# Early sort steps of the router spread over more places: 18, 10 and 12 instead of 28 and 12

## The diff under test

Only place numbers change. Router groups 0 to 5 stand from 225 on at a pitch of 6.2 (before: from 230 at 5.8), and the transposes ahead of the sort at 253 (before 257). Of half 0's first 40 sort steps, 18 stand from 255 on at a pitch of 2.2 (before: 28 from 258.5 at 1.35), 10 from 298.5 on at 0.7, and 12 from 314.5 on at 0.5 (before: 12 from 302 at 0.8). Every item gets 0.4 more at the end. The last router group's items stand at 306 to 314 in both.

```diff
--- before.py
+++ after.py
@@ -324,12 +324,13 @@
     def routing():
         o = [(0, "RW")]
         for n in range(8):
-            p = 216 + (14 + 5.8 * n if n < 6 else 54 if n == 6 else 90)
+            p = 216 + (9 + 6.2 * n if n < 6 else 54 if n == 6 else 90)
             o += [(p, "RA", n), (p + 2.5, "RB", n), (p + 4, "RT", n, 0), (p + 4.5, "RT", n, 1), (p + 6, "RC", n), (p + 8, "RD", n)]
-        o += [(216 + 41, "SP", 0)]
+        o += [(216 + 37, "SP", 0)]
         ex = [(lv, k) for lv in range(10) for k in range(lv + 1)]
-        o += [(216 + 42.5 + 1.35 * n, "SX", 0) + x for n, x in enumerate(ex[:28])]
-        o += [(216 + 86 + 0.8 * n, "SX", 0) + x for n, x in enumerate(ex[28:SORT_EARLY])]
+        o += [(216 + 39 + 2.2 * n, "SX", 0) + x for n, x in enumerate(ex[:18])]
+        o += [(216 + 82.5 + 0.7 * n, "SX", 0) + x for n, x in enumerate(ex[18:28])]
+        o += [(216 + 98.5 + 0.5 * n, "SX", 0) + x for n, x in enumerate(ex[28:SORT_EARLY])]
 
         o += [(216 + 13 + 7 * n, "W1", n) for n in range(4)] + [(296.5 + 1.6 * n, "W1", 4 + n) for n in range(8)]
         o += [(295.5 + 0.62 * n, "EP", n) for n in range(TAIL)]
```

## What the kernel has to compute

```python
x = x + tanh(g_xattn[0]) * _L0_xattn_ref(ctx_768, _layernorm(x), mask, ...)   # 4 batches, 4 heads
x = x + tanh(g_ffn[0]) * _L0_ffn_ref(_layernorm(x), ...)

# in _L0_ffn_ref:
router_scores = softmax(xt @ Wr + br, axis=-1)          # 4096 tokens x 64 experts
order = argsort(-router_scores, axis=0)                 # every expert's scores sorted over all tokens
sorted_vals = take_along_axis(router_scores, order, axis=0)
group_score = sorted_vals.reshape(Tq, 64, 64).sum(axis=1)
_, top_flat = top_k(group_score.reshape(-1), budget)    # the best groups stay, the others become 0
...
fs = fs / (fs.sum(axis=-1, keepdims=True) + 1e-06)
up, gate = xt @ Wup + bup, xt @ Wgate + bgate           # every expert on every token
out = sum_e (silu(up) * gate * fs) @ Wdown + fs @ bdown
```

## Baseline

| | before |
|---|---|
| median of 3 runs | 2268.28 us (2256.2 to 2270.6) |
| profiled execution | 2256.28 us, span 2254.4 us |
| PE busy (share of span) | 2023.0 us (90%) |
| DVE busy | 1685.6 us (75%) |
| ACT busy | 1221.1 us (54%) |
| POOL busy | 670.6 us (30%) |
| chain that ended last, by engine | PE 58%, DVE 22%, ACT 11%, POOL 3% |
| 128x512 f32 DVE TENSOR_TENSOR, line 1011 (+7 forms) | 991 in 713.0 us, mean 752 ns |

### One profiled run, no edit

One profiled execution on the slowest core, in us unless ns is written; L12 is line 12 of the kernel. 1 busy time (PEld: TensorE's weight loads), 2 busy tenths in 40 slices (PEclk: granted clock), 3 DMA queues, 4 the chain that ended last, 5 costly groups with the idle time before them and its releaser, 6 DMA issues.

```text
span 2254.4 us, 39228 instructions
## 1 busy us (share of the span) xinstructions
PE 2023.0 (90%) x14922; PEld 1244.4 (55%) x14922; DVE 1685.6 (75%) x2819; ACT 1221.1 (54%) x2884; POOL 670.6 (30%) x520
## 2 busy tenths in 40 slices
PE   7797888888876899999989999999999988799796
PEld 3454555555544444444456666666666656577543
DVE  5887687776879799857067777777777767677698
ACT  2456877768765566555523333333333366677585
POOL 0305878767875531000000000000000013244353
PEclk7898999999987899999999999999999999899997
DMA  4231000000100465554586666666666660000002
GB/s 121 77 103 55 2 2 1 2 1 3 30 11 1 166 231 235 211 206 174 214 228 200 205 189 194 205 191 197 206 189 199 201 200 1 1 1 2 1 1 75
DMA packets 134331, 255.34 MB, mean 113 GB/s; under 512 B 17868, under 2 KB 62785, under 8 KB 134017
## 3 DMA queue, kind: packets, MB, share of 16 engines
q1 hardware_dynamic: 113616, 185.05, 27.6%
q10 hardware_dynamic: 20529, 67.79, 7.6%
HBM read 169.28 MB, written 82.44 MB: 112 GB/s over the span
## 4 chain that ended last, share of the span: by engine, by line
PE 58%; DVE 22%; ACT 11%; POOL 3%; issue 3%; DMA 2%; SPq 1%; ACTq 0%; DVEq 0%; POOLq 0%
PE ps L489 55%; DVE arena L1011 8%; DVE arena L1020 6%; ACT arena L1962 5%; DVE arena L1014 4%; ACT arena L1712 3%; PE ps L497 3%; DVE arena L1017 2%; DVE arena L1027 1%; POOL arena L2066 1%; POOL arena L2027 1%; ACT arena L1970 1%; SPq L2157 1%; DMA arena<-share_scratch 1%; DMA arena<-in_Wk 1%
## 5 line engine op out<-in xcount | busy, mean ns | idle before, releaser
L489 PE MATMUL ps<-arena 128*128 128x512 f16 (+12 forms) x13708 | 1901.8, 296 | 139.2 <-ACT arena L1712 30.8
L489 PEld LDWEIGHTS ps<-arena 128*128 128x128 f16 (+7 forms) x13708 | 1106.6, 101 | 851.2 <-issue 113.8
L1011 DVE TENSOR_TENSOR arena<-arena 128x512 f32<-128x512 f32 (+7 forms) x991 | 713.0, 752 | 146.5 <-ACT arena L1920 92.4
L1712 ACT ACTIVATE arena<-ps,arena 128x512 f32<-128x512 f32 (+3 forms) x512 | 342.1, 686 | 192.9 <-PE ps L489 159.3
L1011 DVE TENSOR_TENSOR arena<-ps,arena 128x512 f16<-128x512 f32 (+11 forms) x440 | 238.5, 567 | 233.2 <-ACT arena L1716 91.2
L2027 POOL TENSOR_TENSOR arena<-arena 128x4 f32<-128x4 f32 (+3 forms) x50 | 83.8, 1676 | 1099.0 <-DVE arena L1014 1097.7
L1920 ACT CAST arena<-arena 128x512 f16<-128x512 f32 x256 | 158.2, 618 | 435.6 <-DVE arena L1011 428.2
L2066 POOL TENSOR_TENSOR arena<-arena 128x512 f16<-128x512 f32 (+1 forms) x288 | 351.1, 1240 | 74.5 <-ACT arena L1712 73.2
L1712 ACT ACTIVATE arena<-ps 128x512 f16<-128x512 f32 (+1 forms) x512 | 275.3, 609 | 86.2 <-PE ps L489 80.4
L497 PE MATMUL ps<-arena 128*128 128x128 f32 (+4 forms) x1214 | 190.7, 286 | 87.4 <-DVE arena L1011 29.2
L1017 DVE SCALAR_TENSOR_TENSOR arena<-ps,arena 128x512 f32<-128x512 f32 (+5 forms) x270 | 185.1, 688 | 104.7 <-PE ps L489 78.4
(11 more groups left out here) (81 smaller groups left out, 459.2 us busy)
## 6 DMA issues: line engine op xcount, KB each, us to landing
wide_scratch<-arena ACTq DMA_DIRECT2D x128, 512.0 KB, 2.6
arena<-share_scratch SPq DMA_DIRECT2D x512, 128.0 KB, 3.8
arena<-wide_scratch SPq DMA_DIRECT2D x128, 512.0 KB, 4.9
mq_scratch<-arena SPq DMA_DIRECT2D x16, 308.0 KB
vw_scratch<-arena SPq DMA_DIRECT2D x32, 154.0 KB
arena<-mq_scratch SPq DMA_DIRECT2D x16, 308.0 KB, 5.5
arena<-vw_scratch SPq DMA_DIRECT2D x8, 576.0 KB, 6.2
arena<-in_x SPq DMA_DIRECT2D x4, 1024.0 KB, 9.7
```

Source lines behind the costliest of these rows:

```text
L489: return e.matmul(o, l, r, start=start, stop=stop, skip_group_check=True)
L1011: return e.tensor_tensor(o, a, b, op)
L1712: return e.activation(o, i, f, bias=bias, scale=scale)
```

## On the chip

Run time stayed within half a per cent, down by 0.28%.

Over 16 executions each, the kernel took 2254.66 us (median, 2245.13 to 2262.32) after the change and 2258.57 us (2254.54 to 2270.6) before it; the ratio is 0.9972, with a 95% interval from 0.9959 to 0.9986. So the kernel is faster by 0.3 to 0.6%, which is 6 us by the one ratio and 14 us by the other (the two medians of the first comparison lie 3.9 us apart). The profiled execution took 2253.94 us, with a span of 2252.0 us.

A forecast was written before the change was run, and what follows sets the result against it. The prediction took VectorE to bound the end of layer 0's attention. 12 us from ten sort steps taken away and 2 us from the last router group's freed chain made 14 us less: 2254 us, range 2240 to 2268.

The forecast's parts named there:

- VectorE bounds the stretch: End of layer 0's last attention batch, 676 to 757 us: VectorE, busy 77.3 of 81 us, sets the pace.
- Ten steps of 1.7 us, 17 us in all, of which 12 count: Ten sort steps leave VectorE at the attention's end: 1.7 us each, 17 us, 12 counted because of in-order waits between engines.
- Earlier router groups are worth nothing either way: Router groups begin a little earlier, among the score maxima that VectorE handles too: no gain or loss.
- The ten steps fit into VectorE's idle time beside the first early products, so the last router group starts no later: Beside the first early products: ten steps at 1.5 us, 15 us, against 13.5 us of VectorE idle and five steps leaving.
- The last twelve steps, taken out of that group's chain, give 2 us back: Twelve sort steps go behind the last router group and leave its chain free: 2 us back at most, TensorE being busy.
- Later the sort runs beside a full TensorE and costs nothing: Behind the last router group, the rest of the sort runs beside a full TensorE; no time was counted for it.
- The way to a slower end, ten steps at 3 us each that hold TensorE up by 16 us: Attention gains nothing; ten steps beside the weight conversions cost 30 us against 13.5 us of idle, delaying TensorE 16 us: 2285 us.

## Looking back

### Why the prediction had the direction and overstated the size

Forecast were 14 us less, 2254 us. Measured are 6 us less (ratio 0.9972) in one comparison and 14 us less (0.9938) in the other. In the traces, where the stretch ahead of the change can be left out, it is 11 us. That the time itself was met (2254.66 us) is luck: the forecast started from 2268.28 us, the median of three executions, and over 16 executions the kernel before takes 2258.57 us.

The main cause is the forecast one: VectorE paced the end of layer 0's attention, and ten sort steps fewer on it shorten that stretch. Over its last 72 places (the numbers by which all items are ordered) VectorE's work fell from 138.7 to 125.8 us and the stretch from 160.7 to 147.7 us. With the sort steps thinned and the router groups left where they were, the stretch was 148.5 us and the kernel as fast (0.9944).

Point by point:

- **VectorE bounds the stretch: right.** It was busy 76.1 of 79.7 us in the second half. With and without the change it is idle about 22 us of the 72 places (22 to 25 us in all six traces); the stretch's length follows its work.
- **Ten steps of 1.7 us, 17 us in all, of which 12 count: near in the sum, wrong in its factors.** VectorE's busy time fell by 13.0 us for nine steps, 1.4 us a step (the tenth stood just behind the stretch before, too), and VectorE ended the last head 13.0 us sooner. TensorE, which is the busy engine in what follows (32.2 of the next 32.2 us), came to the transposes behind that head only 10.5 us sooner: before, it had waited 3.76 us for VectorE there, and after it no longer does. Another 1.7 us came back on the first of the experts' early products right behind (10.8 instead of 12.5 us, at a mean granted clock of 1.00 instead of 0.86), which the forecast did not have. So 12.2 us against 12 is in part luck.
- **Earlier router groups are worth nothing either way: right only beside the thinned sort.** There the stretch is 147.7 us with them and 148.5 us without. With the router groups moved alone and the dense sort kept, the stretch grew by 4.5 us and the kernel became slower (1.0045): the forecast price of nothing was that of the combination, not of the part.
- **The ten steps fit into VectorE's idle time beside the first early products, so the last router group starts no later: this step failed.** The group's statistics start 32.2 us after the last head's end, and 27.2 us before the change. The ten steps took 20.3 us there, 2.0 us each, where 1.5 were counted, and 5.96 of the 13.5 us of idle time that were counted stand ahead of the first moved step in VectorE's order. VectorE's idle time there fell only from 14.3 to 8.9 us. With the ten steps taken away from this place the group starts after 21.6 us.
- **The last twelve steps, taken out of that group's chain, give 2 us back: this term failed with it.** The chain itself became shorter (from the group's statistics to TensorE's last stall on its transposes 11.2 us before, 7.3 after), but it starts later, and TensorE's stall at the group's transposes is as long as before. TensorE's waits for the group up to 850 us, before (from 756 us):

```profile
PE ps L497 <- DVE arena L1014: 2.0, 1, 2.0
```

and after (from 752 us):

```profile
PE ps L498 <- DVE arena L1015: 2.0, 2, 1.7
```

 Instead of 2 us gained, TensorE took 29.5 us through this part, and 29.4 before. With the ten steps put behind the group as well, the stall was gone and TensorE was past the group some 4 us sooner than with the whole change (186.9 instead of 191.2 us after the start of the 72 places): that is what the ten steps cost here. Behind the group, 1.1 us more were lost over the 1457 us to the end, and their cause stays open. So 12.2 - 0.1 - 1.1 = 11.0, where 12 + 2 = 14 was forecast; the missing 2 us are the main part of the difference. A second trace of the same change gives 11.2 in all.
- **Later the sort runs beside a full TensorE and costs nothing: right, by 2.8 us.** VectorE's sort was done 18.45 us ahead of TensorE before the change and is 2.80 us ahead after it. The forecast did not look at this lead, and it decides where the ten steps may go: put behind the last router group as well, they made TensorE wait 10.9 us for the sort, and the kernel was no faster than before (0.9995), with the attention stretch as short as ever (147.0 us).
- **The way to a slower end, ten steps at 3 us each that hold TensorE up by 16 us, did not come about:** the attention did gain, and the steps took 2.0 us.

### What to carry to other kernels

When work is taken off an engine that paces one stretch and placed later, read where the same engine is next awaited. In this kernel VectorE's lead there was 18.45 us, and the change used up 15.7 of it: TensorE came 11.8 us sooner and VectorE 3.9 us later. Steps put into VectorE's idle gaps on the way, even at a worse price (2.0 instead of 1.4 us each), kept 2.80 us of the lead; put behind the gaps they overran it. When idle time is counted as room for moved work, count only the waits that stand behind the moved work's place in the engine's order. And to judge a change of half a per cent among executions that scatter by as much, measure from the last unchanged instruction ahead of it to a later point that every trace has, on the engine that paces what follows: measured on VectorE the attention's end gained 13.0 us, and on TensorE 10.5.

### What the runs showed that was not expected

**A sort operation costs more beside GpSimd's subtractions.** At the attention's end, while GpSimd subtracted without a break, two 128x512 minimum and maximum operations took 3.12 us, 1.56 us each. Of the next eight, 10.14 us in all, the last two ran behind GpSimd's last subtraction, which ended at 748.60, and took 1.29 us together, 0.65 each. From 857.50 to 900 us, where GpSimd has no instruction, 64 operations took 42.48 us, 0.66 us each. After the change, VectorE in order of time:

```profile
736.63 3.12 DVE L1012 TENSOR_TENSOR arena<-arena 128x512 f32<-128x512 f32 x2
...
740.35 10.14 DVE L1012 TENSOR_TENSOR arena<-arena 128x512 f32<-128x512 f32 x8
...
857.50 42.48 DVE L1012 TENSOR_TENSOR arena<-arena 128x512 f32<-128x512 f32 x64
```

and GpSimd beside the first two of these rows:

```profile
734.44 14.16 POOL L2067 TENSOR_TENSOR arena<-arena 128x512 f16<-128x512 f32 x9
```

There GpSimd, too, needs 1.57 us for a subtraction (its median over the kernel is 1.17 us), and TensorE waits for it (1.03 us before one group of products at 742.39, with GpSimd as the releaser). The Trainium skill (SBUF — State Buffer, "Who interferes with whom") says that a VectorE instruction with two SBUF inputs contends with a GpSimd instruction that reads SBUF, and that the shared port pair is an exclusive lock. The price on VectorE (1.56 against 0.66 us), equal to GpSimd's 1.57, agrees with that; no run moved GpSimd's work away to isolate it. So ten steps have no single price in this kernel: 1.4 us each where they were taken away, 2.0 us where they were put, beside GpSimd's weight conversions.

**The scatter of the times starts early.** The last reciprocal ahead of every moved item starts at 594.30 us in the trace before, at 602.87 and 602.78 us in two others and at 612.25 to 613.67 us in three more, in identical code. In the three late ones the granted clock averaged 0.78 to 0.79 between 100 and 200 us, and in the other three 0.92 to 0.93; here are that stretch in the second trace of the whole change and then in the first one:

```profile
100.00:200.00 100.00, 86.84 (x335) 45.41 (x334) 76.56 (x129) 46.45 (x87) 8.54 (x8) 0.79 0.35 102
```

```profile
100.00:200.00 100.00, 84.30 (x449) 46.86 (x448) 85.20 (x142) 55.47 (x104) 17.35 (x14) 0.92 0.35 102
```

The traces hold 335 matmuls of TensorE there in the one and 449 in the other. What makes the clock differ between executions of the same code stays open; none of the runs was made to tell.
